# One block for the graph and the dense stage, with the first batch's layer end done in the graph stage's last slots

**Trace summary.** One profiled execution on the slowest core, in us unless ns is written; L12 is line 12 of the kernel. 1 busy time (PEld: TensorE's weight loads), 2 busy tenths in 40 slices (PEclk: granted clock), 3 DMA queues, 4 the chain that ended last, 5 costly groups with the idle time before them and its releaser, 6 DMA issues.

```text
span 2058.0 us, 30396 instructions
## 1 busy us (share of the span) xinstructions
PE 1828.8 (89%) x9744; PEld 1128.2 (55%) x9744; DVE 1417.3 (69%) x2877; ACT 1039.3 (51%) x2392; POOL 527.3 (26%) x477
## 2 busy tenths in 40 slices
PE   3999999999999999911899999999999999999996
PEld 2555555555555555400556666666666666666664
DVE  3777777777777777833666677676766767666653
ACT  3444444444444444312565566655666566655552
POOL 0000000000000000008643365434653355534100
PEclk9999999999999999965999999999999999999998
DMA  3233333333333333233323223331233313332011
GB/s 103 108 120 122 129 129 129 129 129 129 129 129 129 129 129 109 93 110 103 100 97 133 98 72 104 127 128 67 96 110 133 122 50 116 113 132 72 19 47 57
DMA packets 105617, 220.23 MB, mean 107 GB/s; under 512 B 12706, under 2 KB 74548, under 8 KB 105460
## 3 DMA queue, kind: packets, MB, share of 16 engines
q1 hardware_dynamic: 96148, 205.52, 28.9%
q10 hardware_dynamic: 9312, 12.79, 1.7%
HBM read 154.32 MB, written 63.95 MB: 106 GB/s over the span
## 4 chain that ended last, share of the span: by engine, by line
PE 33%; issue 6%; ACT 5%; DVE 5%; DMA 4%; POOL 2%; ACTq 1%; SPq 0%; DVEq 0%; POOLq 0%
PE a_ps_f L1263 12%; PE a_ps_p L1314 6%; PE a_ps_o L1327 6%; PE a_ps_s L1303 5%; PE a_ps_m L1263 3%; DVE a_raw L1465 2%; ACT a_prob L1196 2%; ACT a_h L1146 2%; DMA a_rdn_all<-rdn_rows_scratch 1%; DMA a_raw<-raw_scratch 1%; DVE a_prob L1422 1%; DMA a_hmean<-hmean_scratch 1%; DMA rdn_rows_scratch<-a_rdnT 1%; ACTq L1172 1%; ACT a_guest L1208 1%
## 5 line engine op out<-in xcount | busy, mean ns | idle before, releaser
L770 DVE SCALAR_TENSOR_TENSOR g_prob<-g_g_all,g_qb,g_adjT 128x512 f32<-128x512 f32 x768 | 515.3, 742 | 87.7 <-PE g_ps_o L639 87.0
L639 PE MATMUL g_ps_o<-g_prob,g_h 128*33 128x512 f32 x1536 | 381.6, 615 | 24.7 <-DVE g_prob L770 24.7
L1196 ACT ACTIVATE a_prob<-a_prob,a_neg_max 128x512 f32<-128x512 f32 x384 | 273.5, 715 | 123.1 <-DVE a_neg_max L1422 123.1
L1422 DVE CUSTOM_DVE_ANT_0 a_prob<-a_ps_s,a_mask 128x512 f32<-128x512 f32 x384 | 249.0, 686 | 81.4 <-PE a_ps_s L1303 81.0
L639 PEld LDWEIGHTS g_ps_o<-g_prob,g_h 128*33 128x33 f32 x1536 | 91.6, 112 | 245.4 <-issue 187.3
L1314 PE MATMUL a_ps_p<-a_ident,a_prob 128*128 128x128 f32 x1536 | 209.7, 279 | 13.7 <-ACT a_prob L1196 13.7
L379 POOL TENSOR_TENSOR g_rstd<-g_mv,g_minus_half 128x4 f32<-128x4 f32 x16 | 23.3, 1455 | 770.4 <-DVE g_mv L690 755.3
L1327 PE MATMUL a_ps_o<-a_probT,a_v 128*64 128x512 f32 x768 | 207.6, 619 | 5.7 <-DVE a_context L1447 4.3
L1314 PEld LDWEIGHTS a_ps_p<-a_ident,a_prob 128*128 128x128 f32 x1536 | 164.2, 140 | 86.7 <-issue 59.0
L1409 DVE SCALAR_TENSOR_TENSOR a_s_lo<-a_ps_f,a_b_cols,a_s_hi 128x512 fp32r<-128x512 f32 x96 | 72.1, 751 | 199.3 <-ACT a_s_hi L1160 163.3
L1202 ACT ACTIVATE a_probT<-a_ps_p 128x512 f32<-128x512 f32 x192 | 114.1, 594 | 140.2 <-PE a_ps_p L1314 136.3
(11 more groups left out here) (147 smaller groups left out, 3777.8 us busy)
## 6 DMA issues: line engine op xcount, KB each, us to landing
g_g_all<-g_rows_scratch SPq DMA_DIRECT2D x96, 512.0 KB, 5.3
raw_scratch<-g_raw SPq DMA_DIRECT2D x16, 794.0 KB, 4.8
a_raw<-raw_scratch SPq DMA_DIRECT2D x16, 794.0 KB, 7.2
g_xin<-x SPq DMA_DIRECT2D x16, 768.0 KB, 5.8
h_scratch<-g_h SPq DMA_DIRECT2D x16, 768.0 KB, 3.3
gate_scratch<-g_gate SPq DMA_DIRECT2D x16, 768.0 KB, 3.3
a_gate<-gate_scratch SPq DMA_DIRECT2D x16, 768.0 KB, 8.8
a_h<-h_scratch SPq DMA_DIRECT2D x16, 768.0 KB, 9.4
```

Source lines behind the costliest of these rows:

```text
L639: pe.matmul(ps_o[pr % 2][64 * a:64 * a + GE + 1, :], h2[att.parity][:, m, h], prob[:, n % 8], start=m == 0, stop=m == NT - 1).then_inc(pro ...
L770: dve.scalar_tensor_tensor(out=prob[:, n % 8], in0=g_all[:, g_slot(b, pr) + a], scalar=qb[p][:, m, h:h + 1], in1=adjT[p][:, m], op0=ALU.ma ...
L1196: act.activation(tile, tile, ACT.Exp, bias=neg_max[:, h, t:t + 1], scale=-1.0, accum_out=den[:, h, t:t + 1]).then_inc(exp_done.sem, 1)
L1422: dve.tensor_tensor_reduce(out=prob[:, prob_slot(b, g, t, a)], in0=ps_s[a][:, :], in1=mask[b.parity][:, t], scale=-1.0 / AE ** 0.5, scalar ...
```

**Starting point.**

| | before |
|---|---|
| time, median of 3 runs | 2054.54 us (2053.82 to 2059.7) |
| profiled execution, its own time | 2060.09 us |
| its span in the profile | 2058.0 us |
| granted TensorE clock, mean over the span | 0.964 |
| TensorE (PE) busy | 1828.8 us, 89% |
| VectorE (DVE) busy | 1417.3 us, 69% |
| ScalarE (ACT) busy | 1039.3 us, 51% |
| GpSimd (POOL) busy | 527.3 us, 26% |

**Computes.**

```python
def gnn0(feat_in, adj, W, b, w_src, w_dst, H_w, H_b):
    h = jnp.einsum('bnd,ade->bane', feat_in, W)
    th = jnp.tanh(h)
    attn = (jnp.einsum('bane,aeo->bano', th, w_src)
            + jnp.swapaxes(jnp.einsum('bane,aeo->bano', th, w_dst), 2, 3))
    attn = jnp.where(attn >= 0, attn, 0.2 * attn)
    attn = softmax(jnp.where(~adj[:, None], -999.0, attn))
    feat_out = jnp.einsum('banm,bame->bane', attn, h) + b
    feat_out = jax.nn.elu(heads_joined(feat_out))
    gate = sigmoid(feat_in @ H_w.T + H_b)
    return gate * feat_out + (1.0 - gate) * feat_in

def gnn1(s, Wq, bq, Wk, bk, Wv, bv, Wf, bf, graph_mask):
    q, k, v = heads(s @ Wq + bq), heads(s @ Wk + bk), heads(s @ Wv + bv)
    scores = jnp.einsum('bhqd,bhkd->bhqk', q, k) / np.sqrt(64)
    probs = softmax(scores + jnp.where(graph_mask, 0.0, -9e15)[:, None])
    ctx = joined(jnp.einsum('bhqk,bhkd->bhqd', probs, v))
    return ctx @ Wf + bf

x = x + gnn0(relu(layernorm(x)), adj, ...)
x = x + gnn1(relu(layernorm(x)), ..., adj)
```

**Patch.** Both stages stand in one block, so an engine goes from its last graph instruction to its first dense one without a barrier. The tiles of the layer end, its semaphores and the dense weights are made before both stages, with space of their own; tiles that the graph stage no longer needs in its last slot lie where the dense weights and s_hi are written. The end of layer 0 for batch 0 is spread over the graph stage's last seven slots (parts loaded in slot -7, gather in -6 and -5, elu in -5 and -4, blend in -3, add in -2, norm in -1, where -1 is the slot that attends the last batch), and the dense weights are loaded and split in slot -1. What is left ahead of the dense slots is the front of batch 0 beside the layer end of batch 1. In the first dense slot the norm of batch 1 comes 3 entries later and the elu of batch 2 comes 4 entries later than in other slots.

```diff
-def run_slots(eng, slot):
-    slot(None, Batch(0, 0), None)
-    slot(Batch(0, 0), Batch(0, 1), None)
-    last = NBATCH - 1
-    for c in range(1, last):
-        slot(Batch(0, c), Batch(0, c + 1), Batch(0, c - 1))
-    slot(Batch(0, last), None, Batch(0, last - 1))
-    slot(None, None, Batch(0, last))
-def run_slots_ahead(eng, slot):
-    slot(None, None, None, Batch(0, 0))
+def graph_slots(slot):
     slot(None, Batch(0, 0), None, Batch(0, 1))
-    slot(Batch(0, 0), Batch(0, 1), None, Batch(0, 2))
-    last = NBATCH - 1
-    for c in range(1, last - 1):
-        slot(Batch(0, c), Batch(0, c + 1), Batch(0, c - 1), Batch(0, c + 2))
-    slot(Batch(0, last - 1), Batch(0, last), Batch(0, last - 2), None)
-    slot(Batch(0, last), None, Batch(0, last - 1), None)
-    slot(None, None, Batch(0, last), None)
+    for c in range(NBATCH):
+        att, front, ahead = (Batch(0, c + i) if c + i < NBATCH else None for i in range(3))
+        slot(att, front, Batch(0, c - 1) if c > 0 else None, ahead)
+    slot(None, None, Batch(0, NBATCH - 1), None)
+def dense_slots(slot):
+    for c in range(NBATCH + 1):
+        att, front, pre = (Batch(0, c + i) if c + i < NBATCH else None for i in range(3))
+        slot(att, front, Batch(0, c - 1) if c > 0 else None, pre)
...
+FIRST, SECOND = Batch(0, 0), Batch(0, 1)
+class LayerEnd:
...
+        weight = 4 * KT * D
+        size = 3 * 4 * weight + NT * N
+        sb("align", [P, 8])
+        self.base = (nc.sbuf_base + 31) // 32 * 32
+        sb("region", [P, size // 4])
+        self.end = self.base + size
+        self.w_hi = [self.at(f"a_w_hi{i}", [P, KT, D], F32R, i * weight) for i in range(4)]
+        self.w_lo = [self.at(f"a_w_lo{i}", [P, KT, D], F32R, (4 + i) * weight) for i in range(4)]
+        self.stage = [self.at(f"a_stage{i}", [P, KT, D], F32, (8 + i) * weight) for i in range(4)]
+        part = 4 * APAIRS * N
+        self.s_hi = [self.at(f"a_s_hi{i}", [P, APAIRS, N], F32R, 8 * weight + i * part) for i in range(2)]
+        self.s_lo0 = self.at("a_s_lo0", [P, APAIRS, N], F32R, 8 * weight + 2 * part)
+        self.adj8 = self.at("a_adj8", [P, NT, N], U8, 12 * weight)
...
+def norm_stats(dve, le, f):
+    dve.wait_ge(le.x1_done.sem, le.x1_done.done(f, 3 * NT))
+    for t in range(NT):
+        dve.bn_stats(le.stats[:, t], le.h1[:, t]).then_inc(le.stat_done.sem, 1)
+    dve.wait_ge(le.rstd_done.sem, le.rstd_done.done(f, 0))
+    dve.wait_ge(le.shift_done.sem, le.shift_done.done(f, 0))
+    for t in range(NT):
+        dve.wait_ge(le.stat_done.sem, le.stat_done.done(f, t + 1))
+        dve.sem_inc(le.alone_dve, 1)
+        dve.bn_aggr(le.mv[:, t], le.stats[:, t]).then_inc(le.mv_done.sem, 1)
+    dve.wait_ge(le.mv_done.sem, le.mv_done.done(f, NT))
+    dve.tensor_scalar(le.mv[:, :, 1], le.mv[:, :, 1], EPS, None, ALU.add).then_inc(le.var_eps.sem, 1)
...
+        xin = [le.at(f"g_xin{i}", [P, NT, D], F32, i * tile) for i in range(2)]
+        h0 = [le.at(f"g_h0_{i}", [P, NT, D], F32, (2 + i) * tile) for i in range(2)]
...
+            def load_weights():
+                sp.wait_ge(h2_done.sem, h2_done.done(Batch(0, NBATCH - 1), 2))
+                sp.sem_inc(alone_sp, 1)
+                sp.wait_ge(h0_out.sem(Batch(0, NBATCH - 1)), h0_out.done(Batch(0, NBATCH - 1)))
+                sp.sem_inc(alone_sp, 1)
+                for i, w in enumerate((w_q, w_k, w_v, w_f)):
+                    sp.dma_start(le.stage[i][:, :, :], w.rearrange("(k p) n -> p k n", p=P)
+                                 ).then_inc(le.weights_in[i], 16)
             def slot(att, front, tail, ahead):
+                at = None if att is None else att.index - NBATCH
                 if att is not None:
                     for pr in range(G_AHEAD, G_RING):
                         spread_g(att, pr)
+                if at == -3:
+                    load_x(sp, le, x, FIRST)
+                if at == -1:
+                    store_x1(sp, le, x1, FIRST)
+                    load_weights()
...
+                if at == -7:
+                    stored_parts(FIRST)
+                    load_parts(sp, le, parts, FIRST)
+                if at == -1:
+                    load_adj(sp, le, adj, FIRST)
+                    stored_parts(SECOND)
+                    load_parts(sp, le, parts, SECOND)
...
+                if at == -7:
+                    pool.wait_ge(le.consts_in, 16 * 4)
+                    pool.tensor_scalar(le.bias1[:, :], le.bias1[:, :], 1.0, None, ALU.add).then_inc(le.bias_made, 1)
+                    pool.wait_ge(le.bias_made, 1)
+                if at == -6:
+                    gather(pool, le, FIRST, 0)
+                    gather(pool, le, FIRST, 1)
+                if at == -5:
+                    gather(pool, le, FIRST, 2)
+                    gather(pool, le, FIRST, 3)
+                    half_gate(pool, le, FIRST)
+                if at == -3:
+                    for t in range(NT):
+                        blend(pool, le, FIRST, t)
+                if at == -2:
+                    add_guest(pool, le, FIRST)
+                if at == -1:
+                    norm_rstd(pool, le, FIRST)
...
+            def lead(at, pr):
+                if (at, pr) == (-14, 3):
+                    load_consts()
+                if at == -6 and pr == 0:
+                    for t in range(NT):
+                        lone_share(act, le, FIRST, t)
+                if at in (-5, -4) and pr in (1, 3):
+                    exponential(act, le, FIRST, 2 * (at + 5) + pr // 2)
+                if (at, pr) == (-1, 2):
+                    norm_relu(act, le, FIRST)
+                if at == -1 and pr in (3, 4):
+                    weight_hi(act, le, 2 * (pr - 3))
+                    weight_hi(act, le, 2 * (pr - 3) + 1)
...
+            def lead(at, pr):
+                if at in (-5, -4) and pr in (3, 5):
+                    elu(dve, le, FIRST, 2 * (at + 5) + pr // 4)
+                if (at, pr) == (-1, 0):
+                    norm_stats(dve, le, FIRST)
+                if (at, pr) == (-1, 1):
+                    norm_shift(dve, le, FIRST)
+                if at == -1 and pr in (4, 5):
+                    weight_lo(dve, le, 2 * (pr - 4))
+                    weight_lo(dve, le, 2 * (pr - 4) + 1)
...
+        def late(att, entries):
+            return entries if att is not None and att.index == 0 else 0
...
+            load_x(sp, le, x, SECOND)
+            sp.dma_start(bf_all[:, :], b_f.rearrange("(o n) -> o n", o=1).broadcast_to([P, D])).then_inc(bf_in, 16)
+            store_x1(sp, le, x1, SECOND)
...
+            pool.wait_ge(stored.raw_done.sem, stored.raw_done.done(END, 2 * PAIRS))
+            make_mask(FIRST)
+            for t in range(NT):
+                gather(pool, le, SECOND, t)
+            half_gate(pool, le, SECOND)
+            for t in range(NT):
+                blend(pool, le, SECOND, t)
+            add_guest(pool, le, SECOND)
+            pool.wait_ge(stored.raw_out.sem(END), stored.raw_out.done(END))
+            pool.wait_ge(bf_in, 16)
+            dense_slots(slot)
...
+            act.wait_ge(le.consts_in, 16 * 4)
+            for k in range(KT):
+                front_transposed(FIRST, k)
+            for t in range(NT):
+                lone_share(act, le, SECOND, t)
+            act.wait_ge(le.const_lo, 4)
+            for n in range(NT):
+                front_qk(FIRST, n)
+                exponential(act, le, SECOND, n)
+            act.wait_ge(stored.raw_out.sem(END), stored.raw_out.done(END))
+            dense_slots(slot)
...
-            pe.wait_ge(const_made, 3)
-            pe.wait_ge(const_hi, 4)
-            pe.wait_ge(const_lo, 5)
...
+            pe.wait_ge(stored.raw_done.sem, stored.raw_done.done(END, 2 * PAIRS))
+            for k in range(KT):
+                front_transpose(FIRST, k)
+            pe.wait_ge(le.const_lo, 4)
+            for n in range(NT):
+                front_qk(FIRST, n)
+            dense_slots(slot)
...
+                        if e == late(att, 3):
+                            norm_stats(dve, le, f)
+                        if e == late(att, 3) + 1:
+                            norm_shift(dve, le, f)
...
+            for k in range(KT):
+                front_transposed(FIRST, k)
+            for n in range(NT):
+                front_qk(FIRST, n)
+                elu(dve, le, SECOND, n)
+            dve.wait_ge(stored.raw_out.sem(END), stored.raw_out.done(END))
+            dve.memset(rdn[:, :], 0.0).then_inc(rdn_clear, 1)
+            dve.wait_ge(rdn_clear, 1)
+            dense_slots(slot)
...
+        le, stored = LayerEnd(nc, ctx), Parts(sem, steps)
+        block = ctx.enter_context(nc.Block())
+        graph_phase(nc, block, le, stored, x, adj, g_w, g_w_src, g_w_dst, g_h_w, g_h_b, parts, g_rows, x1,
+                    w_q, b_q, w_k, b_k, w_v, b_v, w_f, g_b)
+        dense_phase(nc, block, le, stored, x, parts, x1, rdn_rows, adj, b_f, out)
```

(128 more changed lines are left out.)

383 lines of the change are left out of this document (152 added, 231 removed).

**Forecast.** TensorE was taken to bound both stages, with VectorE close behind in the graph stage. 80 us won between the stages less 15 paid elsewhere gave 65 net: 2054.5 - 65 = 1989.5, predicted as 1989 us, range 1974 to 2008.

**Outcome.** Run time went down by 2.5%.

The changed kernel takes 2003.32 us (median of 4 runs, 2001.22 to 2008.13) against 2054.18 us before (4 runs): a ratio of 0.9751, 95% interval 0.9739 to 0.9763, so it is 51 us faster. The forecast was 1989 us, with 2003 inside its range. The profiled execution, the slowest of the four, took 2008.13 us and has a span of 2006.2 us.

The account below looks back on a forecast made before the run.

Parts of the forecast that it names:

- The main cause: Between the stages: the change takes batch 0's parts load and GpSimd's layer end off the path to the first scores.
- TensorE bounds both stages: Both stages: TensorE is the bound, VectorE close behind in the graph stage; between them TensorE has 1.09 us of work in 76.
- A load of the parts behind the weight loads: Between the stages: batch 0's parts take 25.73 us to load because they stand behind the weight loads.
- The costs: Paid elsewhere, in the graph slots and first dense slot: about 7, 5 and 3 us, 15 us in all.
- between last graph matmul and first scores: Between the stages: the wait of 99.8 us becomes 20, which gives back 80 us.
- graph slots -6 to -2: Late graph stage: waits of the added work cost about 5 us.
- last graph slot: End of the graph stage: four low parts and the norm, some 8 us on VectorE, lengthen it by about 7 us.
- first dense slot: Start of the dense stage: it waits for batch 1's layer end, which costs about 3 us.
- elu finds room in 43.84 of 55 us: Mid graph slot: VectorE is busy 43.84 of 55 us, so elu fits, but GpSimd work beside it may cost waits.
- The other side: Last seven graph slots: added waits hold TensorE 12 us each, 84 against 80 won: 2058 us; slower by over 0.3%: 0.02.

**Why the prediction was nearly right, and where its sum was off.**

**The main cause stands.** The kernel is 51 us faster because the first dense scores now come 17.7 us behind the last graph matmul instead of 99.8. With the layer end of batch 0 alone put back behind the graph stage, that wait is 60.1 us and the kernel takes 28 us more than the change; with the weights alone put back it is 28.9 us and 9 us more. So the layer end is the main part, and the weights a smaller one. A third part is the slow bias load: with it made small in the kernel before, the wait there was 82.2 us instead of 99.8. The rest, some 11 us if the parts add up, was not taken apart; the barrier between the two blocks is in it. I had counted on 80 us here (99.8 down to 20); it was 82. The sum took the wait from its two ends, so it did not depend on what filled it, which I had partly wrong.

**"TensorE bounds both stages" was right for the hand-over.** TensorE did 1.09 us of work in 76 there, so what was taken from there came off the end, less what was paid elsewhere. In the graph slots it was not the whole truth: they grew when VectorE's passes took longer. After the first dense slot the trace of the changed kernel runs 53.1 us ahead of the one before and the stores of the output, batches 0 to 14, come 52.5 to 53.7 us sooner: only the last one gives back 1.2 us.

**"A load of the parts behind the weight loads" was wrong.** The prediction put the 25.73 us that the parts took to land down to the weights. In the kernel before it was another load, the bias of layer 0, spread to 128 partitions in 1536 packets of 128 bytes. From 904 to 916 us of that trace no engine worked and the DMA engines were 5% busy at 10 GB/s. GpSimd needs the bias before it touches the parts, and it stood idle until the bias had landed at 922.1 us; the parts landed 2 us later. With that one load cut to 128 packets and nothing else changed, the parts landed in 7.6 us and the kernel before took 16.7 us less (ratio 0.9919, 0.9902 to 0.9936). A load that shows a long time to landing must be read with the ones in flight beside it, and with what the DMA engines moved meanwhile.

**The costs were the step that failed in size: 15 us in the sum, 31 measured.** Graph slots are counted back from the last, -1, and a term is what the time was to gain or lose there (us):

| term | forecast | measured |
|---|---|---|
| between last graph matmul and first scores | -80 | -82.1 |
| bias load, end of graph slot -14 | not in the sum | +13.9 |
| graph slots -6 to -2 | +5 | +12.1 |
| last graph slot | +7 | +2.8 |
| first dense slot | +3 | +1.9 |

The measured column is from the two traces; with 1.7 us that the graph slots of the kernel after gained elsewhere, ahead of the bias load and between slots -13 and -7, it adds up to the 53 us of lead. The sum had 65: the 12 us between them are the bias load and the slots -6 to -2, less what the last slot, the first dense slot and the wait came out better.

- *The bias load* is the term that I left out. The change moved it from the hand-over, where it held up 17.6 us, into graph slot -14, where it was meant to be off the path. There it held up a store of 24 KB from the other queue for 17.08 us, and with it the g rows of the next batch: VectorE stood idle for 12.66 us and TensorE for 14.09. With the load cut to 128 packets in the changed kernel, the loads behind that store went out 1.7 us after it instead of 17.2, and the kernel ran 14.6 us faster than the change (ratio 0.968 against 0.9751). The three 4-byte bias loads, with 1152 packets, stayed and did no such harm. The load is thus not a new cost but an old one carried along: with it small in both kernels the change is worth 48 us, against 51 with it.
- The Trainium skill, page "DMA: Bandwidth & Descriptors", section "Queues, rings and completion order", says that each DMA engine takes turns, packet by packet, between the queue rows that it has work for. By that a store whose packets stand ready should slip between those of the bias. The trace agrees for its end only: the 24 packets of SyncE's queue went from 217.7 us on beside 144 of the other queue. For the 15 us before, none of them moved, so the store seems to have waited before its packets stood ready. The same section says that the two queues have no descriptor generator of their own, and this would fit, but no run here shows where in the path the store stood.
- *The graph slots* were longer mainly since VectorE was slower, not since it waited. Its probability passes took 8.1 to 9.0 us for eight wholly beside GpSimd's gather, blend and add, and 5.4 us otherwise; the 48 passes of a slot took up to 36.3 instead of 32.2 us. I had written that elu finds room in 43.84 of 55 us; it did, but I priced only what was added to VectorE, not what GpSimd's 31 us do to what it already has. With gather and blend narrowed to 32 of 384 columns, same instructions and waits, three of the slots gave back 7.2 us and their passes were back at 32.2 us; the slot with the add of x, left as it was, kept its length; the kernel took 8 us less than the change, give or take 5. The other 5 us of the 12 were not taken apart: 1 us is the slot that has elu but no GpSimd work, 4 us the slot with the add, where one group of eight passes took 8.08 instead of 5.4 us.
- The Trainium skill, page "GPSIMD Engine Reference", section "Specifications", lists the SBUF interfaces as shared with VectorE, with contention for VectorE instructions that have two SBUF inputs. The passes are of that kind, and the traces agree: 8.95 us against 5.37 for eight.
- *The last slot* cost 2.8 us where I had put 7. Its norm and two of the four low parts are really on VectorE's path, but the last two low parts (2.61 us together) run beside the last evacuation and matmul, and of the 5.2 us of the norm and the other two, 2.8 us lengthened the slot. That the rest went into waits for TensorE that the slot had before was not tested.

**The other side did not come near.** The way to no gain at all was that waits of the added work hold TensorE 12 us in each of the last seven graph slots; the largest loss of one of them was 4.4 us.

**What to carry to other kernels.**

Work moved out of a hole between two stages is worth the hole only less what it does to its new place, and that is more than its own time on its own engine: ask what it slows beside it (here GpSimd's work beside VectorE's passes: 7 us by a run, and likely some of 5 more) and what its transfers hold up (14 us). Look at how a load is cut up, and not only at its bytes, before calling it a constant that can go anywhere: of two loads of 192 KB the one of 128 runs landed in 5.7 us and the one of 1536 in 24.3. Load the distinct numbers once for each partition and let an engine that touches them anyway make the copies. And before work is rearranged around a wait, look at what the DMA engines move during it: a third of this change's 51 us was to be had in the old kernel by making one load small.

**What the runs showed of the hardware.**

- A broadcast load of 1536 packets of 128 bytes took 21.9 to 24.3 us to land and moved about 10 GB/s with the DMA engines 5% busy; transfers issued during it landed only when it was through, from its own queue (794 KB: 25.7 us, against 7.6 us with the load small) and from the other one (24 KB: 17.08 us). Another broadcast of 192 KB, in 128 runs of 1536 bytes, landed in 5.7 us, and three loads of 384 packets of 4 bytes each, issued just ahead in the kernel after, in 2.2 to 2.3 us each. So neither the bytes nor packets by the hundred were enough to make it slow; whether it was their number or the pattern of twelve copies of one run is open.
- Eight VectorE passes over 128x512 with two SBUF inputs took 5.4 us alone and 8.1 to 9.0 us beside GpSimd's 128x384 adds and multiplies; GpSimd's own took 1.1 to 1.4 us there and 0.8 to 1.0 us alone. In the run with the weights put back, VectorE's low parts (128x1152, two SBUF inputs) took 1.7 us each beside them, not 1.3 to 1.4, and GpSimd's own 1.9 us.
- TensorE's granted clock was 0.50 over the empty stretches of the kernel before, the lower of its two levels (1.2 of 2.4 GHz), 0.63 from its first dense transpose to the scores (961 to 986 us), and 0.81 over the same work in the kernel after (913 to 931 us), where it had stood idle for only 1.2 us. From first transpose to first scores it took 24.3 us and 15.9 us, part of it at either level.
